# Moving two operand low parts on VectorE, and one operand high part on ScalarE, behind the last batch's attention multiplications

### Which function is being tuned?

```python
h = _layernorm(x) * (1 + ca) + sa            # x: (4, 512, 512) float32
q, k, v = (_heads(h @ w.T + b) ...)          # 16 heads of 32
qp = elu(q) + 1.0;  kp = elu(k) + 1.0
kv = einsum('bhsd,bhse->bhde', kp, v)
z  = einsum('bhsd,bhd->bhs', qp, kp.sum(axis=2))[..., None]
attn = einsum('bhsd,bhde->bhse', qp, kv) / (z + EPS)
x = x + ga * (attn @ o_w.T + o_b)
h = _layernorm(x) * (1 + cb) + sb
hidden = fwht(silu(h @ W1.T) * (h @ W3.T))   # W1, W3: (2048, 512)
x = x + gb * (hidden @ W2.T)
```

### What does the change do?

On ScalarE, the high part of operand 1 moves from behind the high part of group 0 to behind that of group 3. On VectorE, the low parts of operands 0 and 1 move from between the projection of batch 2 and the multiplications of batch 3 to behind the last multiplication and the low part of the second weight, ahead of the first `residual(NB - 1, t)`. No instruction is added or taken away.

```diff
@@ ScalarE
                 if g + 1 < KT:
                     inverse_out(NB - 1, g + 1)
                 to_hi(("a", NB - 1, g))
-                if g == 0:
+                if g == KT - 1:
                     operand_hi(0, 1)
                 if g == 1:
                     weight_hi(0, 3)
@@ VectorE
                     if t == 1 and b == NB - 1:
                         inverse_lo(b)
                         weight_tr(0, 1)
-                    if t == 3 and b == NB - 1:
-                        operand_lo(0, 0)
                     if t == 1 and b == 0:
                         dve.wait_ge(g_ps, 2)
                         gate(1, kv_bank[0][0:NB, :], 5)
@@ VectorE
                 attention(NB - 1, g)
                 if g < 3:
                     add_residual(dve, NB - 2, g + 1)
-                if g == 2:
-                    operand_lo(0, 1)
             weight2_raw_lo(0)
+            operand_lo(0, 0)
+            operand_lo(0, 1)
             for t in range(TT):
                 residual(NB - 1, t)
                 if t >= 1:
```

### Where does the old version spend its time?

How to read it: one execution, slowest core, us unless ns; L and a number is a source line. 1 busy time by engine, 2 the same in 40 slices (tenths; PEclk the granted TensorE clock), 3 DMA queues, 4 the chain that set the end, 5 groups by cost and what they waited for, 6 DMA issues and landing times.

```text
span 829.0 us, 10308 instructions
## 1 busy us (share of the span) xinstructions
PE 771.3 (93%) x3429; PEld 612.7 (74%) x3429; DVE 609.7 (74%) x885; ACT 353.5 (43%) x592; POOL 465.3 (56%) x352
## 2 busy tenths in 40 slices
PE   6898999999998799699999999977999999999995
PEld 3684786786785587578888888856888888888884
DVE  5877574773788648889889777798767757767758
ACT  3646655655655433444544534322333333333220
POOL 4437427627627808746456355677672563554566
PEclk9999999999999899899999999988999999999998
DMA  8764313513742453434334234302432242241042
GB/s 242 171 159 153 102 52 112 154 51 112 201 81 90 97 169 54 127 75 102 117 88 98 90 67 93 95 16 83 96 88 72 45 94 72 38 101 52 0 153 102
DMA packets 201319, 82.17 MB, mean 99 GB/s; under 512 B 174764, under 2 KB 176816, under 8 KB 201272
## 3 DMA queue, kind: packets, MB, share of 16 engines
q1 hardware_dynamic: 184760, 77.40, 35.1%
q10 hardware_dynamic: 16512, 4.19, 2.2%
HBM read 61.61 MB, written 19.94 MB: 98 GB/s over the span
## 4 chain that ended last, share of the span: by engine, by line
PE 72%; DVE 11%; POOL 6%; issue 5%; ACT 4%; DMA 1%; SPq 0%; ACTq 0%; DVEq 0%; POOLq 0%
PE bank L671 22%; PE bank L673 22%; PE bank L672 22%; DVE u L1804 2%; POOL acc L2165 1%; POOL acc L2162 1%; PE bank L782 1%; DVE inv L1497 1%; DVE stage L1603 1%; POOL h_lo L2041 1%; DVE val L1483 1%; DVE u L1843 1%; DVE bx_lo L1578 1%; DVE xh L1435 1%; DMA xa<-_attn_hidden_states_dram 1%
## 5 line engine op out<-in xcount | busy, mean ns | idle before, releaser
L671 PE MATMUL bank<-bx_hi,aw_hi 128*128 128x512 f32 x452 | 178.2, 394 | 9.2 <-DVE f_lo L1612 6.7
L673 PE MATMUL bank<-bx_hi,aw_lo 128*128 128x512 f32 x452 | 177.9, 394 | 0.0
L672 PE MATMUL bank<-bx_lo,aw_hi 128*128 128x512 f32 x452 | 177.8, 393 | 0.0
L671 PE MATMUL bank<-f_hi,hd_hi 128*128 128x512 f32 x256 | 103.0, 402 | 12.3 <-DVE g L1871 7.1
L671 PEld LDWEIGHTS bank<-bx_hi,aw_hi 128*128 128x128 f32 x452 | 85.8, 190 | 28.6 <-issue 9.9
L673 PE MATMUL bank<-f_hi,hd_lo 128*128 128x512 f32 x256 | 101.9, 398 | 0.0
L672 PE MATMUL bank<-f_lo,hd_hi 128*128 128x512 f32 x256 | 101.6, 397 | 0.0
L672 PEld LDWEIGHTS bank<-bx_lo,aw_hi 128*128 128x128 f32 x452 | 85.8, 190 | 18.5
L673 PEld LDWEIGHTS bank<-bx_hi,aw_lo 128*128 128x128 f32 x452 | 85.7, 190 | 18.5
L2016 POOL TENSOR_TENSOR aw_lo<-ftr,aw_hi 128x512 fp32r<-128x512 f32 x74 | 99.1, 1354 | 0.1
L1804 DVE TENSOR_TENSOR u<-bank,u 128x512 f32<-128x512 f32 x120 | 80.3, 682 | 19.7 <-PE bank L673 19.7
(11 more groups left out here) (210 smaller groups left out, 1660.2 us busy)
## 6 DMA issues: line engine op xcount, KB each, us to landing
fraw<-in_L_ffn_W_dram SPq DMA_DIRECT2D x448, 32.0 KB, 1.8
wmx<-in_L_wmod_dram SPq DMA_DIRECT2D x4, 1024.0 KB, 5.1
c_raw<-in_L_ffn_W_dram SPq DMA_DIRECT2D x16, 256.0 KB
xt<-_attn_hidden_states_dram SPq DMA_DIRECT2D x16, 256.0 KB, 2.7
w_hadamard_scratch<-c_out ACTq DMA_DIRECT2D x8, 512.0 KB, 4.4
x_scratch<-xt SPq DMA_DIRECT2D x16, 256.0 KB, 2.0
f2raw<-w_hadamard_scratch SPq DMA_DIRECT2D x8, 512.0 KB, 3.7
xp<-x_scratch SPq DMA_DIRECT2D x16, 256.0 KB, 2.6
```

The lines of the kernel that those rows point to most:

```text
L671: nc.tensor.matmul(o, l_hi, r_hi, start=first, stop=False)
L672: nc.tensor.matmul(o, l_hi, r_lo, start=False, stop=False)
L673: return nc.tensor.matmul(o, l_lo, r_hi, start=False, stop=last)
```

### How fast was the old version?

| | |
|---|---|
| median of three runs | 832.38 us |
| the profiled execution's own time | 830.73 us |
| its span in the trace | 829.0 us |
| PE busy | 771.3 us (93%) |
| VectorE (DVE) busy | 609.7 us (74%) |
| ScalarE (ACT) busy | 353.5 us (43%) |
| GpSimd (POOL) busy | 465.3 us (56%) |
| mean granted TensorE clock | 0.981 |
| chain that ended last | PE 72%, DVE 11%, POOL 6%, issue 5%, ACT 4% |

### Faster or slower?

The edit hardly moved the run time (-0.4%).

The kernel after takes 828.08 us, the median of 22 runs (825.49 to 831.27), and the kernel before, run beside it, 831.45 us (22 runs, 827.94 to 834.02). The ratio is 0.996 with a 95% interval of 0.9948 to 0.9972: 3.4 us, or 0.4%, faster. The profiled execution of the kernel after took 827.46 us, with a span of 825.7 us. Only the order is changed: the page still counts 10308 instructions.

A forecast was written before the change was run, and what follows sets the result against it. The prediction took the stage, up to about 281 us, as bound by a serial loop, not one engine's load; 3.2 us (low parts) + 2.2 (clock) - 0.5 (bank wait) = 4.9 us gave 827.8 us, range 825.3 to 831.0.

The forecast's parts named there:

- Its sum was 4.9 us: Last batch's output projection: 3.2 us from earlier low parts plus 2.2 us of clock minus 0.5 us of bank wait.
- the gain for the last group is not all kept: Last batch's loop: about 4 us gained for g=3 is partly lost, as GpSimd's g=0 low part starts at 270.80 regardless.
- The last low part ends 3.2 us earlier: GpSimd, last batch: four low parts of about 1.5 us end near 277.2 instead of 280.4, removing 3.2 us.
- VectorE finishes the moved parts at about 281.5: VectorE: the moved parts, now ahead of the first residual multiplication, should be finished at about 281.5.
- the third projection tile may wait 0.5 us for its bank: PE, output projection: the third tile may wait 0.5 us for its bank, subtracted from the gain.
- its way to 833.5 us: Strongest no-gain case: moved parts and GpSimd slow each other, first residual multiplication 3 us later, PE's idle and low clock there.
- The lower clock costs 2.2 us: PE after its idle: some 11 matmul steps at 1.2 GHz took 0.43 us instead of 0.23, costing 2.2 us.
- with about 60% it does not come after the change: PE, last batch: with the long idle gone, the clock's fall does not come, at about 60%; otherwise about 3 us are left.
- The gain reaches the end: Up to the feed-forward's end, PE or chains from its products set the pace, so the gain is expected to reach the end.

### Why was the prediction nearly right, and where its terms were off?

The prediction said 827.8 us and a range of 825.3 to 831.0; the kernel takes 828.08 us (0.4% less than before, interval of the ratio 0.9948 to 0.9972). It gave the higher chance, 0.53, to a gain over 0.5%, and 0.43 to what came, one within 0.5%. It had started from the median of three runs, 832.38 us; of the same kernel, 22 runs have 831.45. Its sum was 4.9 us, and the measured gain is 3.4 us. That its time came so near is in part luck: the start was 0.9 us too high and the sum 1.5 us too large, and the two errors work against each other.

The main cause of the gain: two low parts that VectorE computed inside the serial loop of the last batch's attention delayed GpSimd's row of four low parts, for which PE waits. Count from the start of PE's attend group of g=2, the third of the last batch. PE's first matmul behind the last low part came 11.01 us later before the change and 8.31 us after it. With VectorE's moves alone, ScalarE's left out, that was 8.34 us and the time ratio 0.9965, so ScalarE's move carries nothing that the runs can show. Below, "the projection stretch" is the time from that first matmul to PE's first transposes of the feed-forward, and "the stage" is both together: 28.64 us before and 24.45 us after in the first pair of traces.

- That the gain for the last group is not all kept, since GpSimd's four low parts in a row are a floor: right. Moving only VectorE's first low part gave 9.29 us to the first matmul, moving only the second 9.28, and moving both 8.31. The single gains of 1.72 and 1.73 us do not add up to the 2.70 us of both.
- The last low part ends 3.2 us earlier, each taking about 1.5 us: the mechanism was right and the size off. It was 2.70 us. The four took 6.87 us, 1.7 us each, and the last alone 2.24 us, because VectorE's low part of the second weight now ran at the same time. With that part and the two operands' parts taken off VectorE, the four together took 5.92 us, and PE's first matmul came after 7.35 us.
- VectorE finishes the moved parts at about 281.5, and the third projection tile may wait 0.5 us for its bank: VectorE's first residual multiplication did start at 281.32, but PE gives time back elsewhere. The moved parts slowed GpSimd's bias product to 2.26 us (1.28 with the operands' parts off VectorE) and the weight parts behind it. GpSimd's first bias addition so ended at 285.0; VectorE's residual addition waited 2.49 us for it, the multiplication that frees PE's bank came behind, and PE waited 0.49 us at the first feed-forward product. The projection stretch took 16.14 us, against 15.38 with all three parts off VectorE and 15.35 in the kernel before with its idle filled: 0.79 us. The step that failed is that the sum priced the moved parts by VectorE's queue alone, and not by what they do to GpSimd; that VectorE and GpSimd slow each other stood only in its way to 833.5 us, as a delay of 3 us that did not come.
- The lower clock costs 2.2 us, and with about 60% it does not come after the change: the price fits one trace. In the kernel before with PE's idle filled by ten useless matmuls and nothing else changed, the projection stretch took 15.35 us instead of 17.63, and the ratio was 0.9973 (0.9955 to 0.9990). The clock stayed at 1.00 in the stage in both traces of the kernel after. What the prediction missed is that the kernel before does not always pay: in its second trace the clock fell 6 us earlier, and the whole stage took 25.75 us instead of 28.64. In the kernel after with the two operands' parts off VectorE the clock fell in the stage too.
- The gain reaches the end: right as far as the spread of the traces lets one see. The one large wait behind the stage is 6.7 us before and after. From the first transposes to the end PE took 530.95 us before and 531.42 after, and 530.4 to 532.8 over all ten traces.

Put together: with no fall of the clock in either kernel the stage goes from 26.40 us (11.05 + 15.35, the kernel before with its idle filled) to 24.45, which is 1.95 us for the order alone, with a single trace of the kernel with the idle filled. By the two traces of the unchanged kernel before, whose clock fell late or early, it is 4.19 or 1.30 us, and the measured 3.4 (2.3 to 4.3 by the interval) lies between. That the other 1.4 us are the clock is an estimate and not shown, but the mean granted clock, which is on record for single runs too, fits it: 0.9766 over 56 runs of the kernel before, 0.9792 over 31 of the kernel after, and 0.9795 over 10 of the kernel before with its idle filled. The difference of 0.0026 is some 4.3 us less at 1.2 GHz in a run; at the first trace's price (2.28 us for about 6.8 us at 0.50) that would be 1.4 us. How often the fall comes in this stage stays open, as these means take in the falls elsewhere in the kernel, which shift from run to run as well.

### What carries over to other kernels?

In a serial loop over several engines, look for the engine whose instructions for the loop alone, laid end to end, are longest. Work of others inside the loop costs only what it adds beyond that row, so one move out of two may give most of the gain: here the stage took 24.70 or 24.65 us with one and 24.45 with both. Price moved work also by what it slows on its neighbour: a 128x1024 subtraction on VectorE with both inputs in SBUF costs GpSimd about 1 us (2.24 us instead of 1.3 for a 128x512 low part) when GpSimd has such work at the same time. What the clock costs in one trace need not be its mean cost: take a second trace, fill the idle, or compare the mean granted clock of many runs, before it is put into a sum at full size.

### What did the runs show of the hardware?

VectorE's and GpSimd's instructions with two SBUF inputs take turns. In the kernel after, GpSimd's third low part ends at 275.89; VectorE's weight part, begun at 275.14, at 276.97; GpSimd's fourth low part, begun at 275.85, at 278.09; VectorE's first operand part, begun at 276.89, at 279.17; and GpSimd's bias product, begun at 278.05, at 280.31. Each but the first ends 1.1 us after the other engine's end, a little less than its length when alone (1.21 us for 128x1024 on VectorE, 1.29 for 128x512 on GpSimd). The Trainium skill, "SBUF — State Buffer", section "Who interferes with whom", says that a VectorE instruction with two SBUF inputs contends with a GpSimd instruction that reads SBUF, that the ports they share are an exclusive lock, and that the order of issue decides who blocks. The traces agree: beside each other a GpSimd low part took 2.24 us against 1.3 and a VectorE low part 2.29 against 1.21.

The granted clock fell at different points in two executions of the kernel before (about 278.5 and 272.6), after PE had been idle for 1.0 and 1.4 us. In the kernel after with the two operands' parts off VectorE it fell at 275.9, with no gap of PE over 0.89 us since its attend group of g=2 began at 270.09, while the kernel after, with the same gaps up to that time, kept it. It stayed at 0.50 for about 7 us in the first and 3 us in the second execution of the kernel before. The Trainium skill, "TensorE: Matmul & The Clock Gate", section "What's actually happening", says that the monitor that sets the clock runs freely and is not restarted when a kernel starts. That the time of the fall moved between two executions of one kernel agrees with it.
